# Attention block with a quantised feed-forward on eight cores: projections ahead of attention, 128-token feed-forward tiles, and another order of matmuls within a step

### What does this kernel compute?

```python
def attn(x):                                   # B=4, T=4096, D=1024, 16 heads
    q = rms_norm((x @ Wq) heads of 64)         # the first 32 of each head are used
    kv = x @ Wkv                               # latent, 128 wide
    k = rms_norm((kv @ Wk) heads of 32); v = (kv @ Wv) heads of 32
    p = softmax(causal(q[..., :32] @ k.T / 8))
    return pad(p @ v) @ Wo
def ffn(x):                                    # INNER = 4096
    # _act_quant: round(x * 127 / rowmax) / scale; _weight_quant: -1, 0, 1 times mean(|w|)
    gate = silu(bitlinear(x, w_gate)); up = bitlinear(x, w_up)
    return bitlinear(gate * up, w_down)
x = layernorm(x + attn(x))
x = layernorm(x + ffn(x))
```

### Which lines change?

All projections come before the first attention step. They work on pairs of PSUM banks, with one activation or vector operation on 1024 columns where there were two on 512, and x and the query weights are cast by the DMA (queue of GpSimd) instead of by VectorE. There are four buffers for x instead of two. While attention runs alone the weight stream goes at 0.62 items a step over ten slots; feed-forward starts once the sums of the third matrix are next in the stream, and the third matrix then streams at one item a step. Feed-forward beside attention takes one tile of 128 tokens at a time, so that each slab is fetched once a tile and not once for two tiles, and the down projection of a tile follows the up projection of the next one. The tail keeps units of two tiles. In a step the order is: score pair, den, 4 feed-forward matmuls, score pair, pv, 4 feed-forward matmuls.

```diff
-KEEP = (3, 0, 3)
-RATE = 7.0
-LENT = {4: (8, 10, 12), 6: (9, 11)}
+KEEP = (4, 4, 1)
+RATE = 8.0
...
-                eng = "DVE" if b % 3 == 0 else "ACT"
+                eng = "ACT" if b % 3 == 2 and st["acts"] else "DVE"
...
+        def queries(c5, gi):
+            g = pairs.take()
+            add("qmm", c5=c5, gi=gi, g=g)
+            self.finish(g)
+            x_read[c5] = g.done
+            i, ordinal = square(g)
             yield
+            k, r = inv_rms(i, ordinal, 1.0 / 64.0, False)
             yield
+            add("qout", c5=c5, gi=gi, g=g, k=k, r=r)
+            pairs.give(g)
+            rs_free[k] = g
             yield
...
+        for c5 in (2, 4, 6):
+            jobs += [("x", c5 + 2), ("x", c5 + 3), ("lat", c5), ("k", c5, 0), ("q", c5, 0),
+                     ("k", c5, 1), ("q", c5, 1), ("lat", c5 + 1), ("k", c5 + 1, 0), ("q", c5, 2),
+                     ("k", c5 + 1, 1), ("q", c5, 3)]
...
                         add("score", pair=0, **of)
-                        if old and not ffn_on[0]:
+                        if old:
                             add("den", **old)
+                        yield 0.5
                         add("score", pair=1, **of)
                         add("exp", **of)
-                        if ffn_on[0]:
-                            yield 1
-                            if old:
-                                add("den", **old)
                         if old:
                             after_den(old)
                         pend.append(of)
                         n += 1
-                        if sc >= 3 and not in_down[0]:
+                        if gi or sc >= 3:
                             wo_step(2)
-                        yield 1
+                        yield 0.5
...
-        wlist = (W_UP + W_DOWN) * 8
+        wlist = W_UP + (W_UP + W_DOWN) * 16 + W_DOWN
...
         def ffn():
-            u = 0
             add("swgu")
-            hsA = HSet(0)
-            while u < 8 and not att_over[0]:
+            one = HSet(2)
+            t, last, parts = 0, None, []
+            while t < 16 and (not att_over[0] or t % 2):
+                u, i = t // 2, t % 2
                 while not try_prologue(u):
                     yield None
-                load_w(NW)
-                yield from up(u, hsA)
-                parts, out = quant_parts(u, hsA)
-                for p in parts[:2]:
-                    p()
-                yield -16
-                yield from down(u, hsA, out, parts[2:])
-                u += 1
+                yield from up(u, one, (i,), parts)
+                parts, out = quant_parts(u, one, (i,))
+                if last is not None:
+                    yield from down(last[0], one, (last[1],), last[2], parts)
+                    parts = []
+                last = (u, i, out)
+                t += 1
...
         for part in attention():
-            if not st["proj"]:
-                next(proj_it, None)
-            items += 0.2 if ffn_on[0] else 0.7
-            while items >= 1.0:
-                items -= 1.0
-                stream_step()
...
-            if ffn_it[0] is not None:
-                credit += RATE / 2.0 * part
+            if st["item"] < len(order):
+                items += part if ffn_on[0] else 0.62 * part
+                while items >= 1.0:
+                    items -= 1.0
+                    stream_step()
+            if st["item"] >= n_ffn and ln_done[0] >= 2 and ffn_it is None:
+                withdraw((0, 1, 5, 6))
+                while any(slot_of[it][0] in (0, 1, 5, 6) for it in order[st["item"]:]
+                          if it in slot_of):
+                    stream_step()
+                withdraw((2, 7))
+                st["acts"] = False
+                self.abs = st["abs"]
+                ffn_it = ffn()
                 ffn_on[0] = True
+            if ffn_it is not None:
+                credit += RATE * part
```

More of the change, by code:

```diff
@@ L105, in build @@
         add, ring, count = self.add, self.ring, self.count
-        first = Banks(count, (0, 1, 2, 3, 4, 5))
-        order = [("x", 0, 0), ("x", 0, 1)] + [("wq", q, 0) for q in range(4)]
+        order = []
         for a in range(3):
@@ L114, in build @@
         loads = [it for it in order if it[0] != "keep"]
[L115 to L119, removed]
+        n_ffn = order.index(("sum", 2, 0))
+        slots = [2, 8, 9]
+        lend = {2, 8, 9}
         slot_of = {}
-        landed, used = [0] * 13, [0] * 13
+        landed, used = [0] * 10, [0] * 10
         self.used = used
         stored = [0, 0, 0]
-        st = {"proj": False, "load": 0, "item": 0, "q": 0, "mean": None, "abs": None}
+        st = {"on": False, "load": 0, "item": 0, "q": 0, "mean": None, "abs": None, "acts": False}
         def prefetch():
[L127 to L130, removed]
+            while st["on"] and st["load"] < len(loads):
+                it = loads[st["load"]]
+                free = [k for k in slots if it[1] < 2 or k in (2, 3, 4, 7)]
+                if not free:
                     return
-                k = free.pop(0)
-                it = loads[st["load"]]
+                k = free[0]
+                slots.remove(k)
                 landed[k] += 1
-                add("load", it=it, k=k, used=used[k], main=main, proj=st["proj"], abs=st["abs"])
+                add("load", it=it, k=k, used=used[k], abs=st["abs"])
                 slot_of[it] = (k, landed[k])
-                busy.add(k)
                 st["load"] += 1
@@ L172, in stream_step @@
                 st["q"] += 1
[L173 to L178, removed]
+            if (kind != "sum" or b < 16 - KEEP[a]) and k in lend:
+                slots.append(k)
             prefetch()
@@ L182, in stream_step, with lend_slots, withdraw @@
                 self.wready[a] = tuple(stored)
-        def stream_until(kind, a):
-            while any(it[:2] == (kind, a) for it in order[st["item"]:]):
-                stream_step()
-        def end_loan(c5):
-            for k in LENT.get(c5, ()):
-                in_use.discard(k)
+        def lend_slots(ks):
+            for k in ks:
+                lend.add(k)
+                slots.append(k)
+            prefetch()
+        def withdraw(ks):
+            for k in ks:
+                lend.discard(k)
@@ L211, in latent @@
[L211 to L216, removed]
+        pairs = Banks(count, ("p0", "p1", "p2", "p3"))
+        for b in pairs.ids:
+            count[b] = 0
+        n_sq, n_rs = [0], [0]
+        sq_free, rs_free = [0] * 4, [None] * 2
+        kv_read, x_read = {}, {}
+        self.kv = {}
+        def latent(c5):
+            g = pairs.take()
+            add("lat", c5=c5, g=g)
@@ L231, in inv_rms @@
-        def inv_rms(sqs, inv, banks):
-            g = banks.take()
+            add("square", g=g, i=i, read=sq_free[i])
+            return i, n_sq[0]
+        def inv_rms(i, ordinal, inv, wide):
+            g = pairs.take()
             k = n_rs[0] % 2
             n_rs[0] += 1
-            add("bd", g=g, sqs=sqs)
+            add("bd", g=g, i=i, ordinal=ordinal, wide=wide)
             self.finish(g)
[L237 to L240, removed]
+            sq_free[i] = g.done
+            add("lnexp", g=g, k=k, inv=inv, wide=wide, read=rs_free[k])
+            pairs.give(g)
@@ L269, in keys_values @@
-        def keys_values(c5, hc):
-            g = first.take()
-            add("kmm", c5=c5, hc=hc, g=g)
+        def keys_values(c5, h):
+            g = pairs.take()
+            add("kmm", c5=c5, h=h, g=g)
             self.finish(g)
-            sqs = [square(g, False)]
-            g3 = first.take()
-            add("vmm", c5=c5, hc=hc, g=g3)
+            i, ordinal = square(g)
+            g3 = pairs.take()
+            add("vmm", c5=c5, h=h, g=g3)
             self.finish(g3)
             kv_read[c5] = g3.done
+            add("vout", c5=c5, h=h, g=g3)
+            pairs.give(g3)
@@ L278, in keys_values @@
             yield
-            k, r = inv_rms(sqs, 1.0 / 32.0, first)
+            k, r = inv_rms(i, ordinal, 1.0 / 32.0, True)
             yield
[L281 to L294, removed]
-            yield
[L296 to L299, removed]
+            add("kout", c5=c5, h=h, g=g, k=k, r=r)
@@ L300, in queries2 @@
+            pairs.give(g)
+            rs_free[k] = g
+            yield
+        def queries(c5, gi):
+            g = pairs.take()
+            add("qmm", c5=c5, gi=gi, g=g)
+            self.finish(g)
+            x_read[c5] = g.done
+            i, ordinal = square(g)
             yield
-            x_read[c5] = g0.done
-            k, r = inv_rms(sqs, 1.0 / 64.0, ring)
+            k, r = inv_rms(i, ordinal, 1.0 / 64.0, False)
             yield
-            query_out(c5, gi, g0, k, r, tuple(back))
@@ L325, in build @@
[L325 to L337, removed]
-            if old:
-                next(old)
-            if n >= 4:
-                stream_step()
-            if old:
-                next(old, None)
```

(199 more changed lines are left out.)

537 lines of the change are left out of this document (183 added, 354 removed).

### Where does the old version spend its time?

How to read it: one execution, slowest core, us unless ns; L and a number is a source line. 1 busy time by engine, 2 the same in 40 slices (tenths; PEclk the granted TensorE clock), 3 DMA queues, 4 the chain that set the end, 5 groups by cost and what they waited for, 6 DMA issues and landing times.

```text
span 1583.6 us, 23387 instructions; the slowest of 8 cores (1575.2 to 1583.6 us)
## 1 busy us (share of the span) xinstructions
PE 1286.7 (81%) x7494; PEld 436.5 (28%) x7494; DVE 804.4 (51%) x1158; ACT 825.4 (52%) x998; POOL 320.9 (20%) x350
## 2 busy tenths in 40 slices
PE   2676676588667689888876989899987999999997
PEld 0222122122111122222221222222223444444443
DVE  2227765457627676424464143415334777373753
ACT  2587565678696467657744668676860122020200
POOL 1034412121220122330202301313032102020320
PEclk8876587559556799999987999899997999999999
DMA  9996777688787687723326423353316878586783
GB/s 257 282 269 187 202 219 213 138 240 271 236 234 220 208 245 224 151 76 107 94 94 160 120 81 94 95 146 108 94 60 162 278 235 224 186 202 224 194 196 130
DMA packets 146517, 283.11 MB, mean 179 GB/s; under 512 B 91744, under 2 KB 92000, under 8 KB 133088
## 3 DMA queue, kind: packets, MB, share of 16 engines
q1 hardware_dynamic: 144816, 272.70, 59.1%
q0 software_dynamic: 1584, 8.91, 3.7%
HBM read 235.96 MB, written 33.55 MB: 170 GB/s over the span
## 4 chain that ended last, share of the span: by engine, by line
PE 58%; DVE 15%; issue 10%; DMA 7%; ACT 7%; POOL 2%; SPq 1%; DVEq 0%; ACTq 0%; POOLq 0%
PE ps_w L1050 16%; PE ps_sc L1050 7%; PE ps_sc L995 6%; PE ps_w L1067 5%; ACT PT L1114 4%; PE ps_den L1011 4%; PE ps_sc L1067 3%; PE ps_pv L1025 3%; DVE S L1219 3%; DVE qb L1178 2%; DMA R<-R 2%; PE ps_w L945 2%; DMA R<-scr_x 2%; DMA khat<-wq 2%; PE ps_pv L1050 2%
## 5 line engine op out<-in xcount | busy, mean ns | idle before, releaser
L1114 ACT ACTIVATE PT<-ps_sc,negM 128x1024 bf16<-128x1024 f32 (+3 forms) x640 | 593.3, 984 | 203.6 <-PE ps_sc L995 201.2
L1050 PE MATMUL ps_w<-R,S 128*128 128x512 fp8e4 x1096 | 294.6, 395 | 29.0 <-DVE R L1296 16.4
L995 PE MATMUL ps_sc<-qn,khat 32*128 32x512 bf16 (+3 forms) x1280 | 199.6, 397 | 60.8 <-ACT PT L1114 55.8
L1429 POOL TENSOR_TENSOR PT<-PT,tri 128x512 bf16<-128x512 bf16 x64 | 79.1, 1236 | 528.6 <-ACT PT L1114 528.2
L1011 PE MATMUL ps_den<-PT,ones 128*32 128x512 bf16 (+3 forms) x1280 | 131.4, 401 | 16.3 <-POOL PT L1434 8.0
L1050 PEld LDWEIGHTS ps_w<-R,S 128*128 128x128 bf16 x1096 | 88.5, 99 | 182.9 <-issue 115.2
L1434 POOL TENSOR_SCALAR PT<-PT,hflag_sb 128x512 bf16<-128x512 bf16 x64 | 115.1, 1798 | 109.4 <-ACT PT L1114 109.4
L1067 PE MATMUL ps_w<-R 128*128 128x512 fp8e4 x416 | 113.2, 398 | 21.0 <-DMA R<-R 15.8
L1025 PE MATMUL ps_pv<-PT,vtok 128*32 128x512 bf16 (+3 forms) x1280 | 129.3, 394 | 0.0
L995 PEld LDWEIGHTS ps_sc<-qn,khat 32*128 32x128 bf16 x1280 | 52.7, 93 | 253.9 <-issue 249.9
L1296 DVE SCALAR_TENSOR_TENSOR R<-R,ps_w 128x512 f32<-128x512 f32 x80 | 54.7, 684 | 129.9 <-ACT R L1125 129.9
(11 more groups left out here) (200 smaller groups left out, 1506.4 us busy)
## 6 DMA issues: line engine op xcount, KB each, us to landing
R<-wffn SPq DMA_DIRECT2D x69, 1024.0 KB, 8.4
R<-scr_w SPq DMA_DIRECT2D x128, 512.0 KB, 5.2
wb<-scr_w SPq DMA_DIRECT2D x64, 512.0 KB, 4.7
scr_w<-qb SPq DMA_DIRECT2D x48, 256.0 KB, 7.1
khat<-wffn SPq DMA_DIRECT2D x9, 1024.0 KB, 16.0
vtok<-wffn SPq DMA_DIRECT2D x9, 1024.0 KB, 9.9
R<-xt POOLq DMA_DIRECT2D x7, 1024.0 KB, 13.6
R<-scr_x SPq DMA_DIRECT2D x12, 512.0 KB, 7.2
```

The costliest lines, as they stand in the source:

```text
L995: mm = pe.matmul(ps_sc[:, j * 512 + stc:j * 512 + 512], khat[32 * j:32 * j + 32, kc:kc + 128], qn[32 * j:32 * j + 32, tc * 2048 + gi * 512 ...
L1050: mm = pe.matmul(bank[g.bank], xqT[u % 2][:, i * 1024 + c * 128:i * 1024 + c * 128 + 128], wbuf[k][:, c * 512:(c + 1) * 512], start=(c == ...
L1114: act.activation(PTr[n % NPT][:, 2 * hf:2 * hf + 2, stc:512], PSr[:, 2 * hf:2 * hf + 2, stc:512], AF.Exp, bias=negM[:, 0:1]).then_inc(s_ex ...
L1429: pool.tensor_tensor(at, at, tri.rearrange("p (r n) -> p r n", r=1) .broadcast_to((128, 4, 128)), ALU.mult).then_inc(s_mask, 1)
```

### What were the times without the change?

| | us |
|---|---|
| median of 3 runs | 1585.78 |
| runs | 1584.81 to 1629.4 |
| profiled execution | 1585.65 |
| its span, slowest core | 1583.6 |
| spans of the cores | 1575.2 to 1583.6 |

### Did it help?

Slower: a run takes 9.4% more time than it did.

The changed kernel takes 1738.22 us (median of 4 runs, 1733.41 to 1748.23). Its ratio to the kernel before is 1.0943, 95% interval 1.0899 to 1.0987: slower by 9.4%, where 1542 us was forecast. One run of each kernel (1748.23 and 1629.4 us) fell into a slower state of the chip and is left out of the ratio. Each experiment has its ratio to runs of the kernel before that were timed with it. The profiled execution has a span of 1737.4 us on core 0, at a mean granted clock of 0.86, as before (0.858).

A forecast was written before the change was run, and what follows sets the result against it. Before: ScalarE, VectorE and DMA bound it to about 550 us, then TensorE, near 90% busy, later full. After: 155 + 245 + 411 + 656 + 60 + 35 - 25 = 1537 us; predicted 1542 us, range 1480 to 1622 us.

The forecast's parts named there:

- 448 projection matmuls with a chain of square, sum, root behind each job should take about 155 us: Projections ahead of attention: 448 matmuls, each job followed by square, sum and root, were to take about 155 us.
- 245 us for the 81 steps that follow: Attention steps before feed-forward starts: some 62 MB of weight stream at 250 GB/s were to take 245 us.
- 2.3 us a step: The 81 attention steps before feed-forward: 2.3 us each by their exponentials of 0.93 to 1.02 us.
- 239 steps x 1.72 us: Attention steps shared with feed-forward: 239 at 1.72 us of attention each, as in the kernel before, 411 us.
- 25 us off for hidden waits: Down projection after the next tile's up projection: hides transpose waits (15.8 us), lets the output projection in, minus 25 us.
- I charge 60 us: Third matrix streaming, an item a step, inside feed-forward steps that also fetch 0.5 MB each: 60 us added.
- Tail transitions cost 35 us: Transitions at the tail of the kernel: 35 us added to the sum.
- The named way to a slower kernel: Weight fetch: 1.5 us lost on each of 80 slab pairs gives 1657 us; slower by over 2% had chance 0.17.

### Why was the prediction wrong?

The forecast was 1542 us and a gain; the kernel takes 1738 us, 149 us (9.4%) more than before. The parts below are differences of ratios times 1584 us. The main cause, and the largest single part, is that the projections are finished ahead of attention: done alone to the kernel before, this costs 64 us (1.0407). The order of matmuls within a step and the doubled slab fetch of the 128-token tiles come next: undone alone in the changed kernel they give 31 and 23 us, undone together 64 us. That leaves the changed kernel 86 us behind, 64 for the projections and 22 more. The stream of the third matrix, which now runs inside feed-forward steps, is the likely place of these 22 us: with a quarter of its bytes the changed kernel gained 24 us. That is a price of bytes, not of the move, since the kernel before streams this matrix too. Each of these differences is uncertain by 3 to 9 us, and they come from two base kernels, so that they add up this closely is partly luck.

**The step that failed first: "448 projection matmuls with a chain of square, sum, root behind each job should take about 155 us".** Attention starts at 240 us: the term was 85 us too small. TensorE is busy 138 us up to then, where 448 matmuls at 0.214 us would be 96, and it stands idle for 102. From 100 to 250 us it is busy 93.8 of 150 us at a granted clock of 0.75, ScalarE 63.6, VectorE 69.3, and DMA moves 120 GB/s: no engine is full. TensorE waits for VectorE's multiplications, these wait for ScalarE's roots (69 us in total), and ScalarE waits for matmuls. In the kernel before, 76 exponentials (60.5 us of ScalarE) ran between 100 and 250 us beside such jobs. The sum did put all 320 attention steps behind the projections, and its 245 us for the 81 steps that follow was right: 492 - 240 = 252 us. So it had step 81 at 155 + 245 = 400 us, ahead of the 415 of the kernel before, and it came at 492. (The 2.3 us a step "by their exponentials" doesn't follow from 0.93 to 1.02 us each, which make 1.9 to 2.0, but the sum didn't use it.)

What the loss consists of shows where the projections alone were moved. Feed-forward then starts at 510 us, against 512 before, but at attention step 85 instead of 108. The 23 steps that used to run beside the projections now run beside feed-forward, where TensorE is the busy engine, and from there to the end the kernel takes 1132 us instead of 1071. The weight stream, for which feed-forward waits, was not late. When it was kept running through the projections the kernel got slower still (1665.99 against 1646.95 us), though feed-forward began 48 us earlier (at step 41). The changed kernel itself with its projections woven in again was not run.

**"239 steps x 1.72 us": the price of a step was taken over from another order.** Between steps 115 and 319 the kernel before spends 1.65 us a step beyond 0.214 us for each feed-forward matmul (626 us, 1352 matmuls, 204 steps); the changed kernel spends 1.79 (713 us, 1632 matmuls), and 1.62 with the old order put back (679 us, 1633 matmuls). The prediction put the new order at nothing and even took 25 us off for hidden waits. The waits for transposes did vanish, 15.8 us. But in a full step of 8 feed-forward matmuls TensorE takes 3.24 us instead of 2.81. A score matmul uses 32 of 128 rows; four of them run side by side in 0.32 us, and two also take 0.32 us. The Trainium skill, page "TensorEngine Tiling (Array Packing)", Key Properties, says that different tiles can load weights and multiply in parallel. By that the four can run at once, and the trace agrees (0.32 us for four). The other cost is the change of shape. Four feed-forward matmuls take 0.97 us before another shape, where 4 x 0.214 = 0.86, so a change costs about 0.11 us by these rows; the new order has six changes a step, the old one four. By them 0.21 + 2 x 0.11 = 0.43 us is the whole difference of 3.24 and 2.81. The Trainium skill, the same page and section, says that changing the tiling mode drains the TensorE. The 0.11 us fit that, though no run here shows what happens inside the engine. Over 238 steps 0.43 us would be 102 us. Only 31 us came back when the order alone was undone: the median step fell by 0.43 us, the mean by only 0.17, since the steps then waited for other things, slabs among them (32.5 us instead of 13.1).

**"I charge 60 us" for the third matrix inside feed-forward steps** was too little. Steps 81 to 115 took 211 us, of which 58 are 270 feed-forward matmuls at 0.214; at 1.72 us the 34 steps are 58 us, so the extra is 95 us. Loading only a quarter of the stream's bytes took 28 us off these steps. VectorE stayed busy 75% of the time from 500 to 700 us, with sums and roundings in the same order as the feed-forward's own work; that it holds the rest wasn't tested.

**"Tail transitions cost 35 us"**: behind attention the changed kernel needs 320 us for 1148 matmuls, that is 245 us of matmuls and 75 of gaps; the kernel before had 47 us of gaps there. One-tile work without attention beside it runs at 264 matmuls in 100 us with DMA at 0.89. Waits for slabs are about 32 us of the gaps, and halving the bytes of the loads gave 10 us; the rest of the gaps stays open.

**The named way to a slower kernel, starved slab loads at 1657 us**, was real but not the main one. It was priced at 1.5 us on each of 80 pairs, 120 us. There are 120 pairs beside attention (1924 matmuls, 16 a pair), and halving the bytes gave 23 us, spread over all three stretches in which tiles of 128 tokens are worked on. In the shared stage a pair of slabs had two steps, 6.5 us, and a slab landed in a median of 4.9; the waits sum to 13.1 us.

In terms of the sum, which gave 1537 us (the forecast of 1542 lies 5 us above it without a reason): 1537 + 85 (projections) + 7 (the 81 steps) + 35 (third matrix) + 37 (steps 115 to 319) + 40 (behind attention) = 1741 us, against 1737 in the trace. The 4 us over are 18 feed-forward matmuls before step 81, which are counted twice.

### What carries over to other kernels?

A latency-bound chain of small jobs costs little while another stage runs in its gaps; before taking it out, price its length by its waits and not by the busy time of its main engine, and price what then has to run elsewhere. A step's price holds only for its order on TensorE: count the groups of equal array shape, since a group of narrow matmuls split in two costs a second pass and each change of shape a little more. Halving a tile that reuses streamed weights doubles their loads, and that can cost time (here 23 us) though the median load lands well before it is needed.

### What did the runs show of the hardware?

- Two score matmuls on 32 rows each take as long as four on separate row groups (0.32 us to the next start, at a granted clock of 1.00 in both stretches shown). A change of array shape costs about 0.11 us: four 128x512 matmuls take 0.97 us before another shape, and 0.86 at the 0.214 us each of the full stretches.
- Attention steps without feed-forward run at a granted clock near the lower of the two levels (0.56 from 400 to 500 us, where 0.50 is 1.2 GHz), with TensorE busy 70.8 of 100 us by the records; the shared stage has 0.97 from 900 to 1000 us (2.4 GHz is 1.00), with TensorE busy 91.8 of 100.
- With the weight stream running through the projections, DMA moved 305 GB/s over 200 us with a share of 0.99 (150 to 350 us). Behind attention in the changed kernel, slab loads of 512 KB mixed with transposes and stores reached 246 GB/s at a share of 0.89.
